# Causal masking by constant contraction rows for a quarter of each diagonal block, in a two-layer attention kernel

## The chip, the cores and the metric

One core of a Trainium2 chip. The metric is the device time in microseconds of one execution of the whole program. A core has TensorE (PE; its weight loads are listed apart as PEld), VectorE (DVE), ScalarE (ACT), GpSimd (POOL) and the sync engine (SP), which here only issues DMAs. ACT issues some DMAs too, in line with its own work.

## The reference

The input is x of shape (16, 512, 128): 16 sequences of 512 tokens. Layer 1 (function `layer0`) adds a gated attention and a mixture of experts to x. Layer 2 (function `layer1`) is the one that changes:

```
xn = layernorm(x)
q, k = rotary(xn @ Wq.T), rotary(xn @ Wk.T)      # 16 heads of 8
scores = q @ k.T * 8 ** -0.5, -inf where key > query
out = softmax(scores) @ v, then @ Wo.T
x = x + out + ffn(xn)                            # top-1 LoRA experts on a 128-512-128 network
```

What matters here is the causal mask: in each head's 512 x 512 score matrix, the four 128 x 128 blocks on the diagonal are half masked, the blocks on one side of them are left out.

## The kernel before, in words

All work for layer 2 is in `layer1`. q and k of each head are cut into three bf16 parts, and six products of parts (6 x 8 = 48 rows, `ROWS`) are stacked along the contraction in Q and K. The even head of a pair lies on partitions 0 to 47 and the odd one on 64 to 111, so the matmuls of two heads use different halves of the array's rows and run at the same time. Q and K are triple buffered by sequence.

The scores are computed twice. The first time (`maxima`, line 1256) query blocks are the stationary operand and VectorE takes row maxima (`rowmax`, lines 1527 to 1532) from the banks MB. These maxima go, in three bf16 parts, to rows 48 to 50 of Q beside rows of ones in K. The second time (`scores`, line 1301) key blocks are stationary with 51 rows of contraction, the result lies in TB (and GB in the drain), and ScalarE takes the exponential (line 1152). `values` (line 1325) multiplies it with V.

For each sequence there are four quads of heads, and each quad has five units in either computation (`MUNITS`, `TUNITS`). The first two units (n = 0, 1) hold the one 512-wide block row of two heads, with one diagonal block per head. The other three (n = 2, 3, 4) hold two blocks per head, each with a diagonal block. I call them single and double units. So a sequence has 20 units for the maxima and 20 for the scores, 8 single and 12 double of each.

After a unit's products, `masked` (line 1279) adds -1e30 to its diagonal blocks by four more matmuls (line 1292): for each of two halves of the 128 rows and for each of two banks (heads), an identity of 64 rows times 64 rows of the mask. In `maxima` the first half's mask matmul spans all 128 columns of each diagonal block and the second spans 64 (in a double unit 256 and 128 columns in one instruction). In `scores` it is the other way round, 64 and then 128. The two banks' matmuls of a half use different row halves of the array and run together.

The order of the work is written out by hand: every engine's program goes through turns (one per sequence) of 20 steps k. In each step TensorE issues one unit of maxima, one unit of scores, and then a piece of other work (`general`, lines 1343 to 1400: projections, feed-forward; or `values`). A unit of maxima may only begin when the row maxima of the unit before are done (`max_ok`); a unit of scores when the exponential of the one before is done (`exp_ok`). In step 14 ScalarE issues `load_heads` (lines 1122 to 1131), which first waits until the stores of the attention output (`store_heads`, line 1117, among them that of step 11) have landed. Only then come the two activations `hid` (line 1246) for which TensorE's feed-forward output (line 1436) waits. GpSimd splits q and k (lines 945 to 960), SP stores the parts (line 917) and loads the stacks with 24 DMAs (line 933). After the last turn a hand-written drain runs the remaining 22 units of maxima and 47 of scores.

At the start of the layer, VectorE writes a row of ones (line 1503), SP sends it to memory (line 970), waits for it, and loads it by two DMAs (line 974) into three rows of each half of K.

Of the kernel before, what the change touches and what calls it, by code (L numbers as in the profile page):

```python
# [14 lines left out]
BF16 = mybir.dt.bfloat16  # L15
# [4 lines left out]
P = 128  # L20
NSEQ, S, D = 16, 512, 128
NT = S // P
EPS = 1e-5
MASKED = -1e30
# [6 lines left out]
BUCKETS = 32  # L31
BIASW = P + S
# [4 lines left out]
NH, DH = 16, 8  # L37
# [27 lines left out]


def past(value):

    return value > 0
# [41 lines left out]

def layer0(nc, resid, x_d, prm0_d, cst0_d, cst, skew_d, for_layer1, lora_w):
    with ExitStack() as ctx:
# [7 lines left out]
        identf = cst("ident")  # L121
        identb, selb = sb("identb0", [P, P], BF16), sb("selb", [P, HID], BF16)


# [32 lines left out]
                                                                 sem("skew_in"), sem("bias_ok"))  # L157
        made = sem("made")
        const_ok, rstd_ok, xn_ok = sem("const_ok"), sem("rstd_ok"), sem("xn_ok")
# [30 lines left out]
        @block.sync  # L190
        def _(sp):
            def skewed_bias(sp):
                sp.wait_ge(rows_ok, 2)
                sp.dma_start(skew_d[:, :], rows[:, :]).then_inc(skew_out, 16)
                sp.wait_ge(skew_out, 16)

                sp.dma_start(bias[:, :], bass.AP(tensor=skew_d, offset=P - 1, ap=[[BIASW - 1, P], [1, S]])
                             ).then_inc(skew_in, 16)

            def turn(sp, s, on):  # L200
                if s.i == 1:

                    lo = atc["sel"][0]
                    sp.dma_start(cst_t[0:BUCKETS, 0:lo], cst0_d[0:BUCKETS, 0:lo]).then_inc(hot_in, 16)
                    sp.dma_start(cst_t[:, lo:wc], cst0_d[:, lo:wc]).then_inc(cst0_in, 16)
                if s.i == 2:
                    skewed_bias(sp)

                if past(2 * (s.i - 1)):
                    sp.wait_ge(ln_chain.sem, 2 * (s.i - 1))  # L210
                sp.dma_start(resid[:, bass.ds(s.i * S, S)].rearrange("p (t d) -> p t d", d=D),
                             x_d[bass.ds(s.i, 1), :, :].rearrange("s (t p) d -> p (s t) d", p=P)
                             ).then_inc(x_in[s.par], 16)
            over_sequences(sp, turn, 2, 1)

        @block.gpsimd
# [337 lines left out]
        def _(dve):  # L554
# [108 lines left out]
            def weights_made(dve):  # L663
                dve.wait_ge(cst0_in, 16)
                dve.wait_ge(rest_in, 16)
                nc.vector.tensor_copy(identb[:, :], identf).then_inc(made, 1)
                nc.vector.tensor_copy(selb[:, :], cst0("sel")).then_inc(made, 1)

                nc.vector.tensor_copy(lora_w[:, :], prm("lora_b")).then_inc(made, 1)

            def turn(dve, s, on):
# [89 lines left out]
def layer1(nc, resid, cst, prm, cst1, out_d, scratch, lora_w):  # L761
# [6 lines left out]
    QPART, KPART = (0, 0, 0, 1, 1, 2), (0, 1, 2, 0, 1, 0)  # L768
    ROWS = 6 * DH
    SCALE = DH ** -0.5  # L770
    VW = 16
    qk_d, o_d, r_d, ones_d = scratch
    with ExitStack() as ctx:
# [52 lines left out]
        max_chain, quad_max_chain = Chain(sem("max_chain"), 3), Chain(sem("quad_max_chain"), 3)  # L826
        ones_out, ones_in = sem("ones_out"), sem("ones_in")

# [138 lines left out]
        def _(sp):  # L967

            sp.wait_ge(dset_ok, 1)
            sp.dma_start(ones_d, parts[0:1, 0, 0, :]).then_inc(ones_out, 16)  # L970
            sp.wait_ge(ones_out, 16)
            for half in range(2):
                lo = 64 * half + ROWS
                sp.dma_start(K[lo:lo + 3, :, :, :].rearrange("p b g n -> p (b g) n"),
                             bass.AP(tensor=ones_d.tensor, offset=0, ap=[[0, 3], [0, 3 * NH // 2], [1, S]])
                             ).then_inc(ones_in, 16)

# [55 lines left out]
        def _(pool):  # L1033
            nc.gpsimd.memset(halfneg[:, :], -0.5).then_inc(set_ok, 1)
            def constants_made(pool):

                pool.wait_ge(xn_ok, 1)
                nc.gpsimd.memset(V[:, :, :, :, :], 0.0).then_inc(set_ok, 1)
                pool.wait_ge(set_ok, 2)
                nc.gpsimd.memset(V[:, :, :, :, DH:DH + 1], 1.0).then_inc(set_ok, 1)  # L1040
                nc.gpsimd.memset(low[:, :, :], 0.0).then_inc(set_ok, 1)
                pool.wait_ge(set_ok, 4)
                pool.wait_ge(ones_out, 16)

# [211 lines left out]
        def _(pe):  # L1256
            def maxima(m, j, n):

                if m.i == j == n == 0:
                    pe.wait_ge(set_ok, 4)  # L1260
                    pe.wait_ge(dset_ok, 12)
                    pe.wait_ge(ones_in, 32)
                if j == 0 and n == 0:
# [7 lines left out]
                for i, (h, qt, lo) in enumerate(MUNITS[n]):  # L1271
                    rows, _, g = head(4 * j + h)
                    w = (qt + 1) * P
                    pe.matmul(banks[:, h % 2, lo:lo + w], Q[rows, m.par, g, qt * P:w], K[rows, m.par, g, 0:w],  # L1274
                              start=i < 2, stop=False, skip_group_check=True)

                masked(banks, MDIAG[n], "mask_qk", ((0, P), (P // 2, P))).then_inc(m_ps, 1)

            def masked(banks, at, name, halves):

                for half, (c0, c1) in enumerate(halves):
                    for bank in range(2):
# [18 lines left out]
            def scores(t, q, n):  # L1301
# [16 lines left out]
                for i, (h, kb, lo) in enumerate(TUNITS[n]):  # L1318
# [3 lines left out]
                              Q[rows, t.par, g, kb * P:S], start=i < 2, stop=False, skip_group_check=True)  # L1322
                masked(banks, TDIAG[n], "mask_kq", ((0, P // 2), (0, P))).then_inc(t_ps, 1)

# [177 lines left out]
        def _(dve):  # L1502
            nc.vector.memset(parts[0:1, 0, 0, :], 1.0).then_inc(dset_ok, 1)

            def constants_made(dve):
# [7 lines left out]
                nc.vector.memset(AVB[:, :], 0.0).then_inc(dset_ok, 1)  # L1513
                dve.wait_ge(dset_ok, 12)
                dve.wait_ge(set_ok, 4)
# [159 lines left out]
def program(nc, x_d, prm0_d, cst0_d, cst_d, prm1_d, cst1_d, out_d):  # L1675

    skew_d = nc.dram_tensor("bias_skew", (P, BIASW), F32)
    scratch = (nc.dram_tensor("qk_parts", (3, 2, 3, P, S), BF16).ap(), nc.dram_tensor("head_rows", (3, NH * 32, S), F32).ap(), nc.dram_tensor("recip_rows", (3, NH, S), F32).ap(),
               nc.dram_tensor("ones_row", (1, S), BF16).ap())
    with ExitStack() as ctx:  # L1680
# [7 lines left out]
        lora_w = ctx.enter_context(nc.sbuf_tensor("lora_w", [P, HID], F32))  # L1688
        layer0(nc, resid, x_d, prm0_d, cst0_d, cst, skew_d, (prm1, cst1), lora_w)
        layer1(nc, resid, cst, prm1, cst1, out_d, scratch, lora_w)  # L1690
# [47 lines left out]
def constants(np):  # L1738
# [9 lines left out]
    e = np.arange(E0)  # L1748
    before = np.broadcast_to(np.tile((e[None, :] < e[:, None]).reshape(-1), NT), (P, NT * E0 * E0))
    c0 = pack(np, CONSTS0, {"hot": hot, "sel": sel, "ones": np.ones((P, P), np.float32), "before": before})  # L1750
    c = pack(np, CONSTS, {"ident": np.eye(P, dtype=np.float32),
# [30 lines left out]
```

## Time and profile before

| what | us |
|---|---|
| median of 3 runs (range) | 1162.57 (1162.13 to 1168.66) |
| the profiled execution, its own time | 1168.35 |
| its span, first to last instruction | 1166.5 |
| PE busy | 1071.1 (92%) |
| DVE busy | 781.5 (67%) |
| ACT busy | 612.7 (53%) |
| POOL busy | 489.8 (42%) |

The span is what the trace's times are counted in; 1.85 us of the profiled time lie outside it. The layer that changes begins at about 368 us. A matmul's duration in the rows contains the time through the array, about 0.16 us, so successive matmuls overlap in the rows, and their cost is the distance from start to start.

### The profile page before, as it was taken

To read this page: it belongs to the slowest core of one execution; us is meant where nothing else is said; L and a number is where in the kernel's file an instruction comes from. 1 tells how busy PE (TensorE), PEld (TensorE's weight loads), DVE (VectorE), ACT (ScalarE), POOL (GpSimd) and SP (SyncE) were. 2 spreads that over 40 slices of the span, in tenths; PEclk is the share of its full clock that TensorE was granted. 3 is DMA by queue.
4 is the path that set the end of the run, shared out by engine and by line. 5 is a ranking of instruction groups with operands and counts; after the bars stand their busy time and mean duration, and the time that the engine had idled before them with its cause. 6 is when DMAs were issued, how large, how long until landed. Compare 5 with 4: busy or idle time off the path is not lost.

```text
span 1166.5 us, 24903 instructions
## 1 busy us (share of the span) xinstructions
PE 1071.1 (92%) x9936; PEld 614.8 (53%) x9936; DVE 781.5 (67%) x1615; ACT 612.7 (53%) x853; POOL 489.8 (42%) x476
## 2 busy tenths in 40 slices
PE   6999999999996676999999999999999999999883
PEld 3566666566564333545545545545555555555341
DVE  5787787887874476666667677676676676665540
ACT  3454554554551111665665666565665665655682
POOL 2453443543533063363373373470652652642110
PEclk9999999999998778999999999998999999999997
DMA  5000000000000422433533534533534434435122
GB/s 200 19 10 10 19 10 10 19 10 10 1 1 15 91 51 69 100 103 86 128 113 95 128 104 105 128 87 92 132 89 116 127 91 118 119 98 111 60 69 75
DMA packets 83391, 88.07 MB, mean 75 GB/s; under 512 B 11546, under 2 KB 65835, under 8 KB 83147
## 3 DMA queue, kind: packets, MB, share of 16 engines
q1 hardware_dynamic: 63978, 56.56, 21.4%
q10 hardware_dynamic: 19296, 29.91, 7.7%
q8 instruction: 79, 1.29, 0.5%
q14 instruction: 38, 0.30, 0.1%
HBM read 42.86 MB, written 34.41 MB: 66 GB/s over the span
## 4 chain that ended last, share of the span: by engine, by line
PE 47%; DMA 8%; DVE 6%; issue 2%; POOL 2%; ACT 2%; ACTq 1%; SPq 1%; POOLq 0%; DVEq 0%
PE l_AVB L1338 11%; PE l_MB L1274 8%; PE l_TB L1321 4%; PE l_X L1436 4%; PE l_GB L1388 4%; DMA head_rows<-l_avs 4%; PE l_MB L1292 3%; PE l_TB L1292 3%; DVE l_negmax L1527 2%; DVE l_negmax L1529 2%; DMA qk_parts<-l_parts 1%; PE l_GB L1359 1%; PE l_GB L1361 1%; PE l_X L1379 1%; DMA l_K<-qk_parts 1%
## 5 line engine op out<-in xcount | busy, mean ns | idle before, releaser
L1152 ACT ACTIVATE l_E<-l_TB 128x1024 f32<-128x1024 f32 x297 | 304.0, 1024 | 236.5 <-PE l_TB L1292 236.5
L1527 DVE TENSOR_REDUCE l_negmax<-l_MB 128x2 f32<-128x1024 f32 x124 | 151.7, 1223 | 113.4 <-PE l_MB L1292 112.9
L1529 DVE TENSOR_REDUCE l_negmax<-l_MB 128x2 f32<-128x768 f32 x124 | 118.7, 957 | 84.1 <-PE l_MB L1292 84.1
L1274 PE MATMUL l_MB<-l_K,l_Q 48*128 48x512 bf16 x992 | 123.5, 307 | 40.1 <-DMA l_K<-qk_parts 16.0
L1338 PE MATMUL l_AVB<-l_E,l_V 128*16 128x512 f32 (+3 forms) x2048 | 154.7, 436 | 1.8 <-ACT l_E L1152 1.7
L1274 PEld LDWEIGHTS l_MB<-l_K,l_Q 48*128 48x128 bf16 x992 | 33.7, 94 | 170.4 <-issue 47.8
L1053 POOL TENSOR_SCALAR l_mparts<-l_negmax 128x64 bf16<-128x64 f32 x15 | 5.8, 389 | 278.2 <-DVE l_negmax L1532 278.2
L1321 PE MATMUL l_TB<-l_Q,l_K 51*128 51x256 bf16 (+3 forms) x950 | 114.3, 297 | 0.8 <-ACT l_E L1152 0.8
L1532 DVE TENSOR_REDUCE l_negmax<-l_MB 128x4 f32<-128x1024 f32 x62 | 75.8, 1223 | 36.2 <-PE l_MB L1292 36.2
L1292 PE MATMUL l_MB<-l_mask_qk,l_identb 64*128 64x128 bf16 x620 | 94.5, 230 | 0.0
L226 POOL TENSOR_TENSOR l_rh<-l_rw,l_rr 128x512 f32<-128x512 f32 x64 | 80.7, 1273 | 30.6 <-DVE l_rw L622 30.6
L1338 PEld LDWEIGHTS l_AVB<-l_E,l_V 128*16 128x16 f32 x2048 | 51.8, 96 | 79.0 <-issue 59.7
L1436 PE MATMUL l_X<-params_sb,l_hid 128*128 128x128 f32 x512 | 84.2, 295 | 8.5 <-ACT l_hid L1246 7.1
L1292 PE MATMUL l_MB<-l_mask_qk_swap,l_ident_swap 64*128 64x128 bf16 x620 | 91.9, 230 | 0.0
L1292 PE MATMUL l_TB<-l_mask_kq,l_identb 64*128 64x64 bf16 (+1 forms) x594 | 88.7, 226 | 0.0
L1292 PE MATMUL l_TB<-l_mask_kq_swap,l_ident_swap 64*128 64x64 bf16 (+1 forms) x594 | 86.3, 226 | 0.0
L1436 PEld LDWEIGHTS l_X<-params_sb,l_hid 128*128 128x128 f32 x512 | 66.9, 195 | 21.3 <-ACT l_hid L1246 13.8
L1388 PE MATMUL l_GB<-l_xnT,params_sb 128*128 128x512 f32 x128 | 75.0, 672 | 0.0
L945 POOL TENSOR_TENSOR l_rope<-l_rope,consts_sb 128x1024 f32<-128x1024 f32 x30 | 70.5, 2351 | 3.1 <-DMA l_rope<-l_rope 3.1
L233 POOL TENSOR_SCALAR l_rstd<-l_mv 128x4 f32<-128x4 f32 x16 | 3.7, 229 | 155.3 <-DVE l_mv L684 155.3
L388 PE MATMUL G<-l_xnT,l_params 128*128 128x512 f32 x128 | 65.3, 613 | 2.0 <-DVE l_uq L694 2.0
L427 PEld LDWEIGHTS Y<-l_params,l_hs 128*128 128x128 f32 x512 | 61.0, 191 | 11.4 <-issue 10.6
(196 smaller groups left out, 2261.3 us busy)
## 6 DMA issues: line engine op xcount, KB each, us to landing
head_rows<-l_avs ACTq DMA_DIRECT2D x64, 256.0 KB, 2.5
qk_parts<-l_parts SPq DMA_DIRECT2D x32, 384.0 KB, 4.0
l_Q<-qk_parts SPq DMA_DIRECT2D x192, 64.0 KB
l_K<-qk_parts SPq DMA_DIRECT2D x192, 64.0 KB
l_rope<-l_rope SPq DMA_DIRECT2D x64, 128.0 KB, 2.5
resid<-x SPq DMA_DIRECT2D x16, 256.0 KB, 2.8
l_heads<-head_rows ACTq DMA_DIRECT2D x16, 256.0 KB, 3.9
l_normed<-recip_rows ACTq DMA_DIRECT2D x16, 256.0 KB, 3.4
```

What stands on the lines that cost most here:

```text
L226: nc.gpsimd.tensor_tensor(rh[:, c, :], rw[:, c % 2, :], rr[:, b.par, c, :], ALU.mult).then_inc(rh_ok, 1)
L945: tt(x, x, cst1.tile[:, 0:2 * S], ALU.mult).then_inc(rope_ok, 1)
L1152: nc.scalar.activation(E[:, buf, 1024 * n:1024 * n + 1024], banks[:, :, :].rearrange("p b c -> p (b c)"), ACT.Exp, scale=SCALE).then_inc(e ...
L1274: pe.matmul(banks[:, h % 2, lo:lo + w], Q[rows, m.par, g, qt * P:w], K[rows, m.par, g, 0:w], start=i < 2, stop=False, skip_group_check=True)
L1292: mm = pe.matmul(out, ident[lanes, :], rhs, start=False, stop=half == 1, skip_group_check=True)
L1321: pe.matmul(banks[:, h % 2, lo:lo + w], K[rows, t.par, g, kb * P:(kb + 1) * P], Q[rows, t.par, g, kb * P:S], start=i < 2, stop=False, skip ...
L1338: mm = pe.matmul(AVB[32 * h:32 * h + VW, kb * P:S], V[:, t.par, kb, 4 * q + h, :], E[:, buf, c:c + w], start=(kb == 0), stop=(kb == NT - 1))
L1388: pe.matmul(G[c % 2][:, :], prm("wi")[:, c * P:(c + 1) * P], xnT[:, :], start=True, stop=False)
L1436: mm = pe.matmul(X[:, i * P:(i + 1) * P], hid[:, c, i * P:(i + 1) * P], prm("wof")[:, c * D:(c + 1) * D], start=(c == 0), stop=(c == NC - 1))
L1527: last = red(negmax[:, m.par, 3, h:h + 2], banks[:, :, :], AX.X, ALU.max, negate=True)
L1529: red(negmax[:, m.par, 2, h:h + 2], banks[:, :, 0:384], AX.X, ALU.max, negate=True)
L1532: last = red(negmax[:, m.par, 1, 4 * j:4 * j + 4].rearrange("p (h b) -> p b h", b=2), banks[:, :, :].rearrange("p b (h n) -> p b h n", n=2 ...
```

## The change

Four constant rows are added to the stacks of both Q and K (`PRODUCTS` = 48, `ROWS` = 52), one for each tile of 128 tokens. In K, row t holds -1e30 for the keys in the late half of tile t. In Q, row t holds 1 for the queries in the early half of tile t. Their product masks the quarter of a diagonal block in which all queries are in the early half and all keys in the late half. What remains are two triangles of 64 x 64, so that each mask matmul now spans 64 columns of each diagonal block in both halves. The contraction is 52 rows for the maxima and 55 for the scores. The number of matmuls stays.

The rows (4 for K, then the 3 of ones, 4 for Q) come as part of layer 1's constants, are cast to bf16 by one VectorE copy in layer 1's second turn and stored to memory there. At the start of layer 2 SP issues four DMAs (7 rows into each half of K, 4 into each half of Q, each row 24 times 1 KB) with nothing to wait for; the row of ones, its round trip and the waits for it are gone.

```diff
+STEP_ROWS = NT + 3 + NT
...
-                    sp.dma_start(cst_t[0:BUCKETS, 0:lo], cst0_d[0:BUCKETS, 0:lo]).then_inc(hot_in, 16)
+                    sp.dma_start(cst_t[0:BUCKETS + STEP_ROWS, 0:lo], cst0_d[0:BUCKETS + STEP_ROWS, 0:lo]).then_inc(hot_in, 16)
...
+                if s.i == 4:
+                    sp.wait_ge(steps_made, 1)
+                    sp.dma_start(rows_d, step_rows[BUCKETS:BUCKETS + STEP_ROWS, :]).then_inc(steps_out, 16)
...
+                at = slice(BUCKETS, BUCKETS + STEP_ROWS)
+                nc.vector.tensor_copy(step_rows[at, :], cst0("hot")[at, 0:S]).then_inc(steps_made, 1)
...
-    ROWS = 6 * DH
+    PRODUCTS = 6 * DH
+    ROWS = PRODUCTS + NT
...
-            sp.wait_ge(dset_ok, 1)
-            sp.dma_start(ones_d, parts[0:1, 0, 0, :]).then_inc(ones_out, 16)
-            sp.wait_ge(ones_out, 16)
-            for half in range(2):
-                lo = 64 * half + ROWS
-                sp.dma_start(K[lo:lo + 3, :, :, :].rearrange("p b g n -> p (b g) n"),
-                             bass.AP(tensor=ones_d.tensor, offset=0, ap=[[0, 3], [0, 3 * NH // 2], [1, S]])
-                             ).then_inc(ones_in, 16)
+            for side, (stack, first, n) in enumerate(((K, 0, NT + 3), (Q, NT + 3, NT))):
+                for half in range(2):
+                    lo = 64 * half + PRODUCTS
+                    sp.dma_start(stack[lo:lo + n, :, :, :].rearrange("p b g n -> p (b g) n"),
+                                 bass.AP(tensor=rows_d.tensor, offset=first * S, ap=[[S, n], [0, 3 * NH // 2], [1, S]])
+                                 ).then_inc(rows_in[side], 16)
...
-                masked(banks, MDIAG[n], "mask_qk", ((0, P), (P // 2, P))).then_inc(m_ps, 1)
-            def masked(banks, at, name, halves):
-                for half, (c0, c1) in enumerate(halves):
+                masked(banks, MDIAG[n], "mask_qk").then_inc(m_ps, 1)
+            def masked(banks, at, name):
+                for half in range(2):
+                    c0, c1 = 64 * half, 64 * half + 64
...
-                masked(banks, TDIAG[n], "mask_kq", ((0, P // 2), (0, P))).then_inc(t_ps, 1)
+                masked(banks, TDIAG[n], "mask_kq").then_inc(t_ps, 1)
...
-            nc.vector.memset(parts[0:1, 0, 0, :], 1.0).then_inc(dset_ok, 1)
```

## Rows read from the trace of the kernel before

**Rows 1.** The page: the granted clock of TensorE in 40 slices of the span, in tenths.
```profile
PEclk9999999999998778999999999998999999999997
```

**Rows 2.** The chain of waits, whole span: start us, us, what.
```profile
470.22 1.09 PE l_X L1379 x8
...
779.46 1.09 PE l_X L1379 x8
...
828.30 1.09 PE l_X L1379 x8
...
872.49 1.09 PE l_X L1379 x8
...
916.69 1.09 PE l_X L1379 x8
...
1050.89 1.09 PE l_X L1379 x8
```

**Rows 3.** Timeline of PE, a double unit and a single one: start, us.
```profile
871.54 0.39 PE L1274 MATMUL l_MB<-l_K,l_Q 48*128 48x384 bf16 x4
871.77 0.27 PE L1292 MATMUL l_MB<-l_mask_qk,l_identb 64*128 64x256 bf16 x1
...
871.89 0.21 PE L1292 MATMUL l_MB<-l_mask_qk,l_identb 64*128 64x128 bf16 x1
871.94 0.38 PE L1321 MATMUL l_TB<-l_Q,l_K 51*128 51x384 bf16 x4
...
872.22 0.27 PE L1292 MATMUL l_TB<-l_mask_kq,l_identb 64*128 64x256 bf16 x1
872.42 1.16 PE L1379 MATMUL l_X<-params_sb,l_xnT 128*128 128x128 f32 x8
...
878.97 0.19 PE L1292 MATMUL l_TB<-l_mask_kq,l_identb 64*128 64x64 bf16 x1
...
879.01 0.21 PE L1292 MATMUL l_TB<-l_mask_kq,l_identb 64*128 64x128 bf16 x1
879.15 1.12 PE L1388 MATMUL l_GB<-l_xnT,params_sb 128*128 128x512 f32 x2
```

**Rows 4.** Groups by line and shape: a mask's weight loads (busy us, mean ns).
```profile
L1292 PEld LDWEIGHTS l_MB<-l_mask_qk,l_identb 64*128 64x128 bf16 x620 | 55.7, 97 | 9.3 <-issue 0.5
```

**Rows 5.** Timeline of DVE, the first and last of the row maxima spoken of.
```profile
871.07 0.41 DVE L1530 TENSOR_REDUCE l_negmax<-l_MB 128x2 f32<-128x256 f32 x1
...
907.72 1.22 DVE L1532 TENSOR_REDUCE l_negmax<-l_MB 128x4 f32<-128x1024 f32 x1 [0.16 <-PE l_MB L1292]
```

**Rows 6.** Line 1117's stores; then a timeline where one landed late.
```profile
DMA to landing us min/median/max: 2.0/2.5/8.9
1059.64 0.33 ACTq L1117 DMA_DIRECT2D head_rows<-l_avs  x1
...
1061.86 0.53 ACTq L1130 DMA_DIRECT2D l_denom<-head_rows  x1
...
1064.18 1.06 PE L1436 MATMUL l_X<-params_sb,l_hid 128*128 128x128 f32 x4 [2.01 <-ACT l_hid L1246]
```

**Rows 7.** The chain of waits in the drain; then the stretches: PE, PEld, DVE, ACT, POOL.
```profile
1074.15 0.17 PE l_MB L1292 x4
...
1125.30 0.19 PE l_GB L1292 x4
...
1130.00:1140.00 10.00, 8.27 (x118) 3.27 (x112) 0.55 (x1) 9.09 (x12) 0.00 (x0) 1.00 0.21 66
```

**Rows 8.** Timeline at the start of layer 2.
```profile
367.86 0.48 DVE L1503 MEMSET l_parts<- 1x512 bf16 x1 [0.67 <-PEq L113]
...
369.52 0.64 SPq L974 DMA_DIRECT2D l_K<-ones_row  x2
...
376.74 2.81 SPq L1026 DMA_DIRECT2D l_rope<-l_rope  x4
```

**Rows 9.** DMA queue from 368 to 376 us: packets, MB, share of 16 engines' time.
```profile
q1 hardware_dynamic: 152, 0.15, 10.7%
```

More of the change, by code:

```diff
@@ L109, in over_sequences, with layer0 @@
         turn(eng, Seq(i, n), [0 <= i - k < NSEQ for k in range(stages)])
-def layer0(nc, resid, x_d, prm0_d, cst0_d, cst, skew_d, for_layer1, lora_w):
+def layer0(nc, resid, x_d, prm0_d, cst0_d, cst, skew_d, for_layer1, lora_w, rows_d):
     with ExitStack() as ctx:
@@ L122, in layer0 @@
         identb, selb = sb("identb0", [P, P], BF16), sb("selb", [P, HID], BF16)
+        step_rows = sb("step_rows", [BUCKETS + STEP_ROWS, S], BF16)
         lat, lat_out = sb("lat", [P, S]), sb("lat_out", [P, S])
@@ L157, in layer0 @@
                                                                  sem("skew_in"), sem("bias_ok"))
-        made = sem("made")
+        made, steps_made, steps_out = sem("made"), sem("steps_made"), sem("steps_out")
         const_ok, rstd_ok, xn_ok = sem("const_ok"), sem("rstd_ok"), sem("xn_ok")
@@ L214, in _ @@
             over_sequences(sp, turn, 2, 1)
+            sp.wait_ge(steps_out, 16)
         @block.gpsimd
@@ L768, in layer1 @@
     QPART, KPART = (0, 0, 0, 1, 1, 2), (0, 1, 2, 0, 1, 0)
-    ROWS = 6 * DH
+    PRODUCTS = 6 * DH
+    ROWS = PRODUCTS + NT
     SCALE = DH ** -0.5
     VW = 16
-    qk_d, o_d, r_d, ones_d = scratch
+    qk_d, o_d, r_d, rows_d = scratch
     with ExitStack() as ctx:
@@ L826, in layer1 @@
         max_chain, quad_max_chain = Chain(sem("max_chain"), 3), Chain(sem("quad_max_chain"), 3)
-        ones_out, ones_in = sem("ones_out"), sem("ones_in")
+        rows_in = [sem("k_rows_in"), sem("q_rows_in")]
         def head(h):
@@ L1042, in constants_made @@
                 pool.wait_ge(set_ok, 4)
-                pool.wait_ge(ones_out, 16)
             def split_max(t):
@@ L1260, in maxima @@
                     pe.wait_ge(set_ok, 4)
-                    pe.wait_ge(dset_ok, 12)
-                    pe.wait_ge(ones_in, 32)
+                    pe.wait_ge(dset_ok, 11)
+                    pe.wait_ge(rows_in[0], 32)
+                    pe.wait_ge(rows_in[1], 32)
                 if j == 0 and n == 0:
@@ L1513, in constants_made @@
                 nc.vector.memset(AVB[:, :], 0.0).then_inc(dset_ok, 1)
-                dve.wait_ge(dset_ok, 12)
+                dve.wait_ge(dset_ok, 11)
                 dve.wait_ge(set_ok, 4)
@@ L1678, in program @@
     scratch = (nc.dram_tensor("qk_parts", (3, 2, 3, P, S), BF16).ap(), nc.dram_tensor("head_rows", (3, NH * 32, S), F32).ap(), nc.dram_tensor("recip_rows", (3, NH, S), F32).ap(),
-               nc.dram_tensor("ones_row", (1, S), BF16).ap())
+               nc.dram_tensor("stack_rows", (STEP_ROWS, S), BF16).ap())
     with ExitStack() as ctx:
@@ L1688, in program @@
         lora_w = ctx.enter_context(nc.sbuf_tensor("lora_w", [P, HID], F32))
-        layer0(nc, resid, x_d, prm0_d, cst0_d, cst, skew_d, (prm1, cst1), lora_w)
+        layer0(nc, resid, x_d, prm0_d, cst0_d, cst, skew_d, (prm1, cst1), lora_w, scratch[3])
         layer1(nc, resid, cst, prm1, cst1, out_d, scratch, lora_w)
@@ L1749, in constants @@
     before = np.broadcast_to(np.tile((e[None, :] < e[:, None]).reshape(-1), NT), (P, NT * E0 * E0))
+    tile, late = np.arange(S) // P, np.arange(S) % P >= P // 2
+    own = tile[None, :] == np.arange(NT)[:, None]
+    steps = np.concatenate([np.where(own & late, MASKED, 0.0), np.ones((3, S)), (own & ~late).astype(float)])
+    hot = np.concatenate([hot, np.pad(steps, ((0, 0), (0, BIASW - S))).astype(np.float32)])
     c0 = pack(np, CONSTS0, {"hot": hot, "sel": sel, "ones": np.ones((P, P), np.float32), "before": before})
```

## The prediction

> **What bounds the kernel now.** I read the page first. TensorE is busy 92% of the span and its granted clock stays high through nearly all of layer 2 [rows 1], but a busy TensorE only says where to look. Second the chain of waits. In layer 2 the projection of V (step 10 of each turn) recurs with a period of 44.20 us where nothing disturbs it, and 13 periods from turn 3 to turn 16 take 580.67 us, 44.67 each [rows 2]. The 0.47 above 44.20 come in a few turns, above all one of 48.84 us [rows 2]. Third the timeline of PE and of DVE over one undisturbed turn, to see what starts each of its 20 units of maxima:
>
> - In 8 of 20 the unit starts 0.05 to 0.06 us after VectorE finishes the row maxima of the unit before. The first shown ends at 871.48 [rows 5] and the next products start at 871.54 [rows 3]. Before the last shown, at 909.00 us, VectorE ends at 908.94 [rows 5].
> - In 3 VectorE had ended 0.08 to 0.10 before, so TensorE has only 0.03 to 0.05 us to give.
> - In 9 TensorE's own stream is the limit: it was busy with values, projections or feed-forward, once behind a wait on ScalarE.
>
> So the turn is a loop in which TensorE's maxima always count, and its scores and other work count only where VectorE isn't later.
>
> **What a mask matmul costs.** Two banks' mask matmuls run together, so a half costs one distance from start to start. In a double unit of maxima the 256-wide half takes 0.12 us (871.77 to 871.89) and the 128-wide one 0.05 (871.89 to 871.94) [rows 3]. Hence 128 columns cost 0.055 us, and narrowing the first half from 256 to 128 saves 0.055 to 0.06. I take 0.055. In the scores the second half is narrowed. After a 256-wide one the next weights-bound work starts 0.20 us later (872.22 to 872.42), after a 128-wide one 0.14 (879.01 to 879.15) [rows 3]: 0.055 again. In single units 128 columns become 64. A 64-wide pair takes 0.03 to 0.04 (878.97 to 879.01) [rows 3] against 0.055 to 0.06, so I take 0.027. For the second half of a single score unit, what a 64-wide pair leaves before a 128-row weight load isn't shown: nothing or 0.027; I take 0.027, as the distance followed the width from 256 to 128.
>
> The Trainium skill, "TensorE: Matmul & The Clock Gate", section "LDWEIGHTS (loading the stationary operand)", speaks against this: a load takes its columns over 1.2 GHz, however few its rows, so 107 ns for each 128-column identity. If that set the pace of the mask pairs, the columns saved would be worth nothing. The 64-wide pair here is followed by the next after 0.04 us.
>
> Four more rows of contraction cost nothing: 48 and 51 rows already lie within a half of 64, and the number of columns and instructions doesn't change. I keep the durations of the products.
>
> **The sum over a turn.**
> - Maxima: 12 double units by 0.055 and 8 single by 0.027 are 0.88 us. In every turn ScalarE issues `load_heads` and then makes `hid`, about 3 us in which TensorE's feed-forward waits; two double units fall beside it, 0.11 less. Left 0.77.
> - Scores: also 0.88 in all. They count before the 9 starts that are TensorE's (0.34 us, one of them through ScalarE's chain), in part before the 3 with little slack (0.03 + 0.05 + 0.03), and not at all before the 8 of VectorE. With rounding, 0.47. The other 0.41 become TensorE's wait for VectorE.
> - Together 1.24 us of 44.20. Bounds: 0.77 if VectorE is late everywhere, 1.76 if nowhere.
>
> Thirteen turns give 16.1 us (10.0 to 22.9). From 452 to 470 us, where only maxima run beside row maxima, I add 0.4. From 414 to 452 GpSimd's split of the second sequence and its DMAs set the pace: nothing.
>
> **The drain.** From 1066 to 1126 us the chain passes 25 mask groups of double units and 18 of single ones (from 1074.15 on 0.17 to 0.19 us for the double ones, the last at 1125.30) [rows 7], worth 25 x 0.055 + 18 x 0.027 = 1.9 us. Row maxima and exponentials stand close beside it; I take two thirds, 1.3 (0.6 to 2.1). Later ScalarE is busy 9.09 of 10 us [rows 7] and hides the masks.
>
> **The wait for the stored heads.** In step 14 ScalarE cannot issue the load before the store of step 11 has landed. Undisturbed the load is issued 0.50 us after the store of step 14 and some 7.2 us after that of step 11. Landings take 2.0 to 8.9 us [rows 6], as the stores share the DMA engines with the stacks' loads. In 5 of 13 turns the landing is late: the load comes 0.76, 1.27, 1.67, 1.15 and 2.22 us after the store instead of 0.50, the last shown (1059.64 to 1061.86) with TensorE idle 2.01 us [rows 6]. In two more it lands less than 0.1 us before it is needed. Behind the wait stand ScalarE's two `hid`, the next exponential, TensorE's feed-forward, and then everything. The change shortens TensorE's way to that point, while GpSimd's split (16 us) and the DMAs stay as long. Counted from the store of step 11 the way shrinks by 0.25 us, counted from step 3, where the split starts, by about 0.65. With 0.45 in between, 5 late turns lose 5 x 0.45 and the two near ones 0.8: 3.0 us given back. Bounds: 1.5, and 6 us where later waits also cost some clock.
>
> **The start.** The memset of 0.48 us on VectorE is gone, and LayerNorm's statistics start 0.4 us earlier [rows 8]. The copy added in layer 1 is as long a row, at most 0.5 us. The constant rows become 528 packets of 1 KB (22 rows by 24) instead of 144. The old ones went at (0.107 x 16 x 8 us) / 152 = 90 ns a packet [rows 9], each row on an engine of its own. If rows 0 to 3 of all four DMAs meet on the same engines, these have 96 packets, 8.6 us. They can start at about 369, before the 369.52 of now, and end by 378; the rotary swap, on the path, is issued from 376.74 [rows 8] on the same queue. So its landing may slip by 0 to 3 us; I take 0.3. In all +0.3 us (-0.8 to +3). In layer 1 SP's wait at turn 4 comes two turns after its copy and costs nothing, and the store of 11 KB lies before prefetched x loads. If the copy were late, x of sequence 4 would be late by as much, with more than 10 us of cover.
>
> **Sum.** 16.1 + 0.4 + 1.3 - 3.0 - 0.3 = 14.5 us. The profiled execution took 1168.35 (span 1166.5 and 1.85 around it), so it would take 1153.9. It was a long one: the median of the runs shown is 5.8 lower, about as much as its late landings and the half clock after them cost. I suppose that a run of the median has fewer of them; its masks are the same. From 1162.57 I get **1148**.
>
> **Rivals.**
> - *TensorE is the limit nearly everywhere.* For it: 92% busy. Against it: 8 starts at VectorE's heels. Gain 22.9 + 0.4 + 2.1 - 2 = 23.4, time 1139. Chance 0.10.
> - *Only the maxima count, and the landing takes more.* For it: the 0.03 to 0.05 us of slack are at the resolution of the view, and in late turns everything from step 3 to 14 is lost. Gain 10.0 + 0.4 + 0.6 - 4 - 0.3 = 6.7, time 1156. Chance 0.20.
> - *The weight loads set the pace of the mask pairs.* A load is recorded with 97 ns [rows 4], more than 64 columns last, and there are as many as before. Were each pair to wait for its own, the masks would cost the same as now and only the start would change: 1162.9. Against it: the 0.04 us between pairs [rows 3], and eight pairs of loads in a double block make 8 x 0.097 = 0.78 us, just the 0.89 - 0.11 that the block would take. Chance 0.05. The rule quoted above from the Trainium skill, "TensorE: Matmul & The Clock Gate", would bring this about.
> - *Slower, by the landing and the clock.* The turn of 48.84 us instead of 44.20, 4.6 more [rows 2], is one in which the load waited over a microsecond and TensorE went on at half clock, to be seen in the slice from 787 to 816 us [rows 1]. If TensorE arrives 0.65 us earlier, waits of 0.6 and 0.8 pass a microsecond too. The change is worth 17.5 us without the landing; it takes four more such turns to lose it, and seven to be slower by 1%. With five: 1162.6 - 17.5 + 23.2 = 1168. Only four turns would pass a microsecond by my count. Chance 0.04.
> - My forecast, with a gain of 9 to 20: 0.61.
>
> An effect under 1% (11.6 us) isn't told from none by a measurement of this kernel. Of my forecast's 0.61, 0.12 lies between 9 and 11.6 us of gain. So faster by over 1% has 0.10 + 0.49 and the upper end of the second rival, 0.05: 0.64. Slower by over 1% has 0.03, the rest is 0.33. The range leaves out the last two rivals and the ends: 1139 to 1158.
>
> **What would show it.** The period from one V projection to the next should be 42.7 to 43.2 us where undisturbed; the chain's mask groups 0.11 (double) and 0.06 (single) for now 0.17 and 0.09. VectorE's starts should govern 11 or more of 20 units, and ScalarE's load should be late in seven or more turns. The first products of layer 2 should start within 1 us of 413.7. I am wrong if the second pair of masks still comes 0.09 us or more after the first, if the period falls by less than 0.9 or more than 1.6 us, or if late loads and half clock take more than 6 us.

## The result, and the profile after

| what | before | after |
|---|---|---|
| median of 20 runs each, us | 1162.12 (1158.01 to 1172.77) | 1156.26 (1151.3 to 1164.11) |
| ratio | 1 | 0.995 [0.9932, 0.9968] |
| the profiled execution, us | 1168.35 | 1154.99 |
| its span, us | 1166.5 | 1153.2 |

The kernel is 5.9 us faster, 0.5%, where I had forecast 14.5 us from the median then shown. That is less than the 1% that my chances called a difference. A second comparison, told below, gave 0.9914 [0.988, 0.9947], about 10 us. The profiled execution of before was a long one, so the 13.4 us between the two profiles is more than either comparison supports.

The page of the kernel after: busy time of each engine, then the granted clock in 40 slices.
```profile
PE 1043.6 (91%) x9920; PEld 602.4 (52%) x9936; DVE 781.4 (68%) x1615; ACT 613.0 (53%) x853; POOL 488.7 (42%) x476
...
PEclk9999999999999578799999999999999999999997
```
TensorE's busy time fell by 27.5 us, from 1071.1. That is not the gain: matmuls overlap in the rows, and much of it lies beside VectorE. The low slices lie at the start of layer 2, as in [rows 1], and are a little lower there; the single lower slice at 787 to 816 us is gone.

The chain of waits of the kernel after: the projection of V in step 10 of turns 3, 12, 13 and 16.
```profile
481.10 1.09 PE l_X L1393 x8
...
871.56 1.09 PE l_X L1393 x8
...
914.67 1.09 PE l_X L1393 x8
...
1044.40 1.09 PE l_X L1393 x8
```
The undisturbed period is 914.67 - 871.56 = 43.11 us, where [rows 2] have 44.20. The thirteen periods take 563.3 instead of 580.67. But the first row stands at 481.10, and in [rows 2] at 470.22: the changed kernel comes 10.9 us late into its turns. So the spans differ by +10.9 (up to turn 3), -17.4 (thirteen turns) and -6.8 (after the last projection, 115.6 before and 108.8 now), -13.3 together. The two last terms are masks and the disturbances of single executions, mixed; for the first my sum had 0.3.

The timeline of PE of the kernel after, one double unit and one single unit of the same turn.
```profile
870.95 0.22 PE L1306 MATMUL l_MB<-l_mask_qk,l_identb 64*128 64x128 bf16 x1
871.01 0.21 PE L1306 MATMUL l_MB<-l_mask_qk,l_identb 64*128 64x128 bf16 x1
871.07 0.38 PE L1335 MATMUL l_TB<-l_Q,l_K 55*128 55x384 bf16 x4
...
871.35 0.21 PE L1306 MATMUL l_TB<-l_mask_kq,l_identb 64*128 64x128 bf16 x1
...
871.49 1.16 PE L1393 MATMUL l_X<-params_sb,l_xnT 128*128 128x128 f32 x8
...
877.89 0.19 PE L1306 MATMUL l_TB<-l_mask_kq,l_identb 64*128 64x64 bf16 x1
877.93 0.19 PE L1306 MATMUL l_TB<-l_mask_kq,l_identb 64*128 64x64 bf16 x1
878.04 1.12 PE L1402 MATMUL l_GB<-l_xnT,params_sb 128*128 128x512 f32 x2
```
The masks do what was forecast. In the double unit of maxima the halves follow one another after 0.06 and 0.06 us (870.95, 871.01, 871.07), where [rows 3] have 0.12 and 0.05. In the scores what follows the 128-wide second half comes after 0.14 (871.35 to 871.49) instead of 0.20. The 64-wide pair of a single unit is followed by the next after 0.04 and by the projection after 0.11. Over the turn from 871 to 914 us VectorE's maxima govern the start of 11 of the 20 units, where it was 8.

In the drain the chain of waits of the kernel after has 0.11 to 0.13 for the double mask groups, for the 0.17 to 0.19 of [rows 7].
```profile
1097.02 0.11 PE l_TB L1306 x4
...
1098.23 0.13 PE l_MB L1306 x4
...
1124.52 0.13 PE l_GB L1306 x4
```

Where do the 10.9 us come from? The timeline of the kernel after, from the first rows of the program and from the start of layer 2.
```profile
15.60 0.27 DVE L662 TENSOR_SCALAR l_table_cols<-l_consts,l_params 32x128 f32<-32x128 f32 x1 [10.37 <-DMA l_consts<-consts]
...
372.94 0.70 SPq L988 DMA_DIRECT2D l_K<-stack_rows  x2
372.97 0.87 DVE L1648 BATCH_NORM_STATS2 l_st<-resid 128x6 f32<-128x128 f32 x4 [0.54 <-PEq L116]
373.69 0.71 SPq L988 DMA_DIRECT2D l_Q<-stack_rows  x2
...
381.52 2.81 SPq L1040 DMA_DIRECT2D l_rope<-l_rope  x4
...
386.82 1.23 DVE L960 TENSOR_TENSOR l_rope<-l_rope,consts_sb 128x1024 f32<-128x1024 f32 x1 [3.86 <-DMA l_rope<-l_rope]
```
Two things are new. VectorE waits 10.37 us at the very start for the first load of constants; its first product comes at 15.60 us, in before at 6.19. And the rotary swap, issued at 381.52 for the 376.74 of [rows 8], is used only 5.3 us later (386.82), in before 2.7 us. The statistics of layer 2 start at 372.97 instead of 368.28, and its first products at 419.0 instead of 413.7.

The queue of the kernel after, from the issue of the constant rows to that of the swap: packets, MB, share of 16 engines' time in the 9.5 us from 372 to 381.5.
```profile
q1 hardware_dynamic: 453, 0.45, 31.9%
```
Per packet that is 0.319 x 16 x 9.5 us / 453 = 107 ns. On average five of 16 engines were busy, and after 8.6 us about 90 of the 528 packets of 1 KB were still to go when the swap was issued into the same queue.

### The profile page after: what moved, and what is told of

Its sections match the earlier page's. It is cut to its first block, busy times and chain, and to the rows that moved or that the text cites. A ratio compares the mean times of both kernels' runs of the same rounds, so it can differ in the third digit from the quotient of the medians.

```text
span 1153.2 us, 24890 instructions
## 1 busy us (share of the span) xinstructions
PE 1043.6 (91%) x9920; PEld 602.4 (52%) x9936; DVE 781.4 (68%) x1615; ACT 613.0 (53%) x853; POOL 488.7 (42%) x476
## 4 chain that ended last, share of the span: by engine, by line
PE 41%; DMA 8%; DVE 7%; POOL 3%; issue 2%; ACT 2%; ACTq 2%; SPq 1%; POOLq 0%; DVEq 0%
PE l_AVB L1352 11%; PE l_MB L1288 8%; PE l_GB L1402 4%; PE l_TB L1335 4%; PE l_X L1450 4%; DMA qk_parts<-l_parts 2%; DVE l_negmax L1539 2%; DMA head_rows<-l_avs 2%; DMA l_K<-qk_parts 2%; PE l_MB L1306 2%; DVE l_negmax L1544 2%; PE l_TB L1306 2%; DVE l_negmax L1541 1%; PE l_GB L1375 1%; PE l_X L1393 1%
## 5 line engine op out<-in xcount | busy, mean ns | idle before, releaser
L1288 PE MATMUL l_MB<-l_K,l_Q 52*128 52x512 bf16 x992 | 123.2, 306 | 46.7 <-DMA l_K<-qk_parts 19.6
L1288 PEld LDWEIGHTS l_MB<-l_K,l_Q 52*128 52x128 bf16 x992 | 33.7, 94 | 179.5 <-DVE l_negmax L1542 52.8
L1335 PE MATMUL l_TB<-l_Q,l_K 55*128 55x256 bf16 (+3 forms) x950 | 113.7, 296 | 0.8 <-ACT l_E L1165 0.8
L1306 PE MATMUL l_MB<-l_mask_qk,l_identb 64*128 64x64 bf16 x620 | 80.6, 207 | 0.0
L1306 PE MATMUL l_MB<-l_mask_qk_swap,l_ident_swap 64*128 64x64 bf16 x620 | 78.0, 207 | 0.0
L1306 PE MATMUL l_TB<-l_mask_kq,l_identb 64*128 64x64 bf16 (+1 forms) x594 | 75.7, 204 | 0.0
L1306 PE MATMUL l_TB<-l_mask_kq_swap,l_ident_swap 64*128 64x64 bf16 (+1 forms) x594 | 73.2, 204 | 0.0
L436 PEld LDWEIGHTS Y<-l_params,l_hs 128*128 128x128 f32 x512 | 61.0, 191 | 11.4 <-issue 10.6
L436 PE MATMUL Y<-l_params,l_hs 128*128 128x128 f32 x512 | 66.5, 277 | 0.0
```

Source lines behind the costliest of these rows:

```text
L436: pe.matmul(Y[:, t * P:(t + 1) * P], hs[:, b.par, c, t * P:(t + 1) * P], prm("down")[:, c * D:(c + 1) * D], start=(t == c == 0), stop=Fals ...
L1306: mm = pe.matmul(out, ident[lanes, :], rhs, start=False, stop=half == 1, skip_group_check=True)
L1335: pe.matmul(banks[:, h % 2, lo:lo + w], K[rows, t.par, g, kb * P:(kb + 1) * P], Q[rows, t.par, g, kb * P:S], start=i < 2, stop=False, skip ...
```

## The experiments

My theory after seeing this: the masks are worth what I forecast, and the start costs some ten microseconds, most of it through a load of constants of 32 rows that the change made 43 long. Rivals: the gain of the masks is smaller (only the maxima count), the loads of the constant rows are the whole loss, or the late landing of the stored heads takes the gain back. They ran in three groups, each on a chip of its own and beside the kernel before, whose median there was 1168.6 us beside pad48, before_hot43, wide and by_buffer, 1166.69 beside m_only, t_only, load15 and before_hot45, 1168.47 beside the rest. A ratio is the one on record with its interval; it differs from the quotient of the two medians by up to 0.003. The medians of different groups are not compared.

**1. Only the size of the first load (pad48).** The changed kernel, with 48 rows in the first load instead of 43; the rows 43 to 47 are read and not used.
```diff
-                    sp.dma_start(cst_t[0:BUCKETS + STEP_ROWS, 0:lo], cst0_d[0:BUCKETS + STEP_ROWS, 0:lo]).then_inc(hot_in, 16)
+                    sp.dma_start(cst_t[0:48, 0:lo], cst0_d[0:48, 0:lo]).then_inc(hot_in, 16)
```


> The changed kernel, with the first load of layer 1's constants over 48 rows instead of 43 (rows 43 to 47 are zeros that nothing reads). Theory A: the 43-row load runs on one DMA engine, lands at 15.5 us and starts layer 2 some 5 us late. 48 rows spread over 16 engines: VectorE's table product starts near 6.3 us instead of 15.6, layer 2 starts at 367.5 to 369 us instead of 372.9, and the time falls by 4 to 5 us, to about 0.991 of before. Rival B: the load is late because of its 33 more KB behind the parameters on shared queues; then 48 rows change nothing or make it a little later, ratio 0.995 or above.

Measured: 1152.43 us, ratio 0.9848 [0.9815, 0.9882]. Its timeline:
```profile
6.39 0.27 DVE L662 TENSOR_SCALAR l_table_cols<-l_consts,l_params 32x128 f32<-32x128 f32 x1 [0.69 <-DMA l_params<-params]
...
364.94 0.87 DVE L1648 BATCH_NORM_STATS2 l_st<-resid 128x6 f32<-128x128 f32 x4 [0.54 <-PEq L116]
...
373.49 2.81 SPq L1040 DMA_DIRECT2D l_rope<-l_rope  x4
...
379.61 1.23 DVE L960 TENSOR_TENSOR l_rope<-l_rope,consts_sb 128x1024 f32<-128x1024 f32 x1 [4.29 <-DMA l_rope<-l_rope]
```
With five more rows VectorE starts 9 us sooner: the wait now ends with another load, at 6.39. Layer 2 starts at 364.94, some 3 us ahead of what I had expected; why isn't shown. With this one number mended the change is worth 1.5%, more than the 0.991 that I had expected, and the interval holds the 0.9875 (1148 / 1162.57) of my forecast. The swap is still used 6.1 us after its issue, so that part of the loss is another.

**2 and 3. The same number in the kernel before (before_hot43, before_hot45).** The load of constants has 43 or 45 rows instead of 32, and nothing else changes.
```diff
-                    sp.dma_start(cst_t[0:BUCKETS, 0:lo], cst0_d[0:BUCKETS, 0:lo]).then_inc(hot_in, 16)
+                    sp.dma_start(cst_t[0:43, 0:lo], cst0_d[0:43, 0:lo]).then_inc(hot_in, 16)
```


> The kernel before, with nothing changed but 43 rows in that load instead of 32. Theory A: layer 2 starts about 5 us later (372 to 373) and the time is 1.004 of before. Rival B: 11 more rows cost at most 0.5 us, ratio 1.000.

> The kernel before with 45 rows in the first load of constants. Theory A (the number of engines is the largest up to 16 that divides the number of rows: 15 for 45, one for 43): VectorE's table product starts at 6.2 to 7 us, although two rows more are loaded than in the version with 43, where it started at 15.2. Rival B (more bytes behind the parameters): 15 us or later.

Measured: with 43 rows 1176.5 us, 1.0065 [1.0034, 1.0097], slower; with 45 rows 1172.12 in its one run. The first product of VectorE, with 43 rows:
```profile
15.24 0.27 DVE L653 TENSOR_SCALAR l_table_cols<-l_consts,l_params 32x128 f32<-32x128 f32 x1 [10.05 <-DMA l_consts<-consts]
```
and with 45:
```profile
8.18 0.28 DVE L653 TENSOR_SCALAR l_table_cols<-l_consts,l_params 32x128 f32<-32x128 f32 x1 [2.35 <-DMA l_params<-params]
```
The 8.18 misses the 6.2 to 7 that I had expected, but it isn't the load of constants that VectorE waits for there. The load itself, its size and its time from issue to landing, in the kernel before, in before_hot45 and in pad48:
```profile
l_consts<-consts SPq DMA_DIRECT2D x1, 96.0 KB, 3.4
...
l_consts<-consts SPq DMA_DIRECT2D x1, 135.0 KB, 3.8
...
l_consts<-consts SPq DMA_DIRECT2D x1, 144.0 KB, 4.0
```
For the 43 rows (129 KB) the view has no landing, but VectorE waits for it until 15.24, 14 us after the issue at 1.22. It is not the amount: 45 and 48 rows carry more than 43 and land 10 us sooner. The Trainium skill, "DMA: Bandwidth & Descriptors", section "Why a DMA increments its semaphore by 16 and not by 1", states that such a transfer is spread over as many engines as the largest number up to 16 that divides the slowest dimension of both its sides. By this 32 and 48 rows go to 16 engines, 45 to 15, and 43, a prime, to a single one. The trace agrees about the 43: in the kernel before with 43 rows the packets from 14.9 to 17 us, around that landing, took 6.5% of 16 engines' time, as much as one engine has. Its queues there (packets, MB, share):
```profile
q10 hardware_dynamic: 7, 0.04, 4.3%
q1 hardware_dynamic: 8, 0.02, 2.2%
```
Between 15 and 16 engines no row here decides, as 3.4, 3.8 and 4.0 us follow the size too.

The cost stays until layer 2. Its statistics start at 372.97, 373.10 and 372.69 us in the three profiles with 43 rows, mean 372.9, and at 364.9 to 368.3 in the eleven others, mean 366.2: 6.7 us, against the 0.65% (7.6 us) of this comparison.

**4. The constant rows without the narrow masks (wide).** As pad48, but with the masks as wide as before, so that only the loading of the rows and four more rows of contraction remain.
```diff
-                masked(banks, MDIAG[n], "mask_qk").then_inc(m_ps, 1)
+                masked(banks, MDIAG[n], "mask_qk", ((0, P), (P // 2, P))).then_inc(m_ps, 1)
...
-                masked(banks, TDIAG[n], "mask_kq").then_inc(t_ps, 1)
+                masked(banks, TDIAG[n], "mask_kq", ((0, P // 2), (0, P))).then_inc(t_ps, 1)
```


> The changed kernel with the 48-row load, but with the mask matmuls as wide as before (the quarter is then masked twice). Only the constant rows and their loads are left of the change. Theory A: the turn is 44.2 us again, the rotary swap of the first sequence lands 2.6 us later than before, ratio 1.002. Rival C: four more rows of contraction cost something themselves (or save something elsewhere): the turn is then away from 44.2 by over 0.1 us.

Measured: 1173.16 us, 1.0013 [0.9978, 1.0047]. Its chain of waits:
```profile
876.11 1.09 PE l_X L1392 x8
...
920.30 1.09 PE l_X L1392 x8
```
The period is 44.19, that of before to 0.01: four more rows of contraction cost nothing, and the whole fall of the period belongs to the width of the masks.

**5 and 6. Narrow masks in one computation only (m_only, t_only).** As pad48, the narrow masks only in the maxima, or only in the scores; the other keeps the widths of before.
```diff
-                masked(banks, TDIAG[n], "mask_kq").then_inc(t_ps, 1)
+                masked(banks, TDIAG[n], "mask_kq", ((0, P // 2), (0, P))).then_inc(t_ps, 1)
```
(m_only; t_only widens `mask_qk` instead, as in the first two lines of the diff of wide.)

> The 48-row version with only the masks of the maxima narrowed; those of the scores are as wide as before. By my sum over a turn the maxima are worth 0.77 us, so the undisturbed turn is 43.4 us (44.18 before, 43.10 with both). Rival: the maxima are worth all that the change brings, since VectorE is late everywhere: 43.1.

> The 48-row version with only the masks of the scores narrowed. By my sum the scores are worth 0.47 us where TensorE is the limit: the undisturbed turn is 43.7 us. From the 1.08 measured with both and if the maxima have their 0.77, the scores alone give 0.3 to 0.4: 43.8. Rival: VectorE's slack is gone only when the maxima are narrowed too, then the two alone add up to more than both together.

Measured: maxima alone 0.9939 [0.9915, 0.9964], scores alone 0.9986 [0.9956, 1.0015]. The chain of waits of the kernel with narrow maxima:
```profile
867.71 1.09 PE l_X L1392 x8
...
911.21 1.09 PE l_X L1392 x8
```
and with narrow scores:
```profile
741.45 1.09 PE l_X L1392 x8
...
785.24 1.09 PE l_X L1392 x8
```
Periods of 43.50 and 43.79. Against 44.19 the maxima are worth 0.69 and the scores 0.40, and their sum is the 1.08 of both to 0.01. The ratios agree less well: 0.6% and 0.1% beside the 1.5% of pad48, which ran on another chip. So a single column of the maxima is worth nearly twice one of the scores, as the loop with VectorE has it.

**7. The constant rows in two goes (by_buffer).** As pad48, but at the start of layer 2 only the rows of buffer 0 are loaded (176 packets); those of buffers 1 and 2 are issued behind the swap of the second sequence, and TensorE waits for them ahead of its first use.
```diff
+            constant_rows(0, 1, rows_in)
...
+                    if a.i == 1:
+                        constant_rows(1, 3, more_rows_in)
...
+                if m.i == 1 and j == n == 0:
+                    pe.wait_ge(more_rows_in[0], 32)
+                    pe.wait_ge(more_rows_in[1], 32)
```


> The changed kernel with the 48-row load, and the constant rows loaded in two goes: at the start of layer 2 only for the first of the three buffers (176 packets instead of 528), the rest behind the swap of the second sequence. Theory A: the first swap lands after 2.1 to 2.5 us instead of 4.67 and the time is 2 to 3 us below that of the 48-row load alone. Rival D: the swap's delay is made good by the stores and loads behind it, so the time is the same within 0.5 us; or the second go delays the second sequence, and it is slower.

Measured: 1153.25 us, 0.9855 [0.9826, 0.9884]. Its timeline:
```profile
374.05 2.81 SPq L1045 DMA_DIRECT2D l_rope<-l_rope  x4
...
376.73 1.23 DVE L961 TENSOR_TENSOR l_rope<-l_rope,consts_sb 128x1024 f32<-128x1024 f32 x1 [1.24 <-DMA l_rope<-l_rope]
```
The swap is used 2.7 us after its issue, as in before, where pad48 has 6.1. So the slip is the constant rows ahead of it in the queue: that is shown. The first products start at 411.6 for pad48's 413.9. But the time is that of pad48 within the intervals, not the 2 to 3 us less that I had expected, so what the slip is worth at the end isn't resolved. The lead is not lost in the second sequence, to which the other 352 packets moved: it is 3.0 us at the projection of V of turn 3 and 5.0 at the last one. In this one execution it goes in what follows, which takes 114.6 us for pad48's 110.2.

**8. The changed kernel and the one before, once more (after_again, before_again).** Both unchanged; the second has a single run.

> The changed kernel as it is, beside its repairs: layer 2 starts 4 to 8 us later than in the versions with 48 rows, ratio 0.992 to 0.997, 5 to 11 us above the 48-row version.

> The kernel before, once more with a profile: is its layer 2 start at 368.3 us, 3.3 later than in the 48-row version, a mark of the kernel or of that execution, whose granted clock fell twice before 35 us? I expect 365 to 369, and 365 if the clock doesn't fall.

Measured: 1159.13 us, 0.9914 [0.988, 0.9947]; the kernel before 1167.86 in its one run. Layer 2 starts at 373.10 in the first and at 367.3 in the second, the projection of V of turn 3 at 485.16 and 473.13. So the late start is the kernel's and not the execution's. The gain here is 10 us, and 6 in the comparison of the result; the intervals overlap, and whether the difference is more than scatter isn't shown.

**9 to 11. The load of the stored heads one step later (load15, before_load15, best).** `load_heads` is issued in step 15 and not 14, so that ScalarE's two `hid` come ahead of it: in pad48, in the kernel before, and in by_buffer (best).
```diff
-                    if k == 14 and on[4]:
+                    if k == 15 and on[4]:
```


> The 48-row version with ScalarE's load of the stored heads issued in step 15 instead of 14, behind the two activations for which TensorE's feed-forward waits. If the late landings and the 1.2 us of issuing before these activations cost what I took them for, no activation waits for a landing any more, the undisturbed turn falls by 0.6 us or more (to 42.5 or below) and the disturbed ones vanish: 8 us or more below the 48-row version. Rival: TensorE then waits for VectorE instead, in the unit behind, and the undisturbed turn stays within 0.2 us of 43.1; only the disturbed turns, 1 to 4 us in all, are won.

> The kernel before with only the load of the stored heads moved to step 15. If the load in step 14 costs the same with wide masks: undisturbed turn 43.5 us or below and ratio 0.99 or below. Rival: it costs only the late landings: turn 44.0 to 44.2, ratio 0.996 to 1.0.

> 48-row load, constant rows in two goes, load of the stored heads in step 15. If the three add up: undisturbed turn as in the version with the load in step 15 alone, first products of layer 2 at 411 to 412, ratio 0.975 to 0.98. If the two goes bring nothing in the end, the same time as the version with the load in step 15, within its interval.

| kernel | us | ratio | period, us |
|---|---|---|---|
| before_load15 | 1151.64 | 0.984 [0.98, 0.988] | 43.46 |
| load15 | 1139.72 | 0.9785 [0.9756, 0.9813] | 42.31 |
| best | 1136.29 | 0.9709 [0.9665, 0.9754] | 42.30 |

The chain of waits of load15:
```profile
860.14 1.09 PE l_X L1393 x8
...
902.45 1.09 PE l_X L1393 x8
```
and of the kernel before with this edit:
```profile
863.52 1.09 PE l_X L1379 x8
...
906.98 1.09 PE l_X L1379 x8
```
The edit takes 0.7 to 0.8 us off each undisturbed period in either kernel: before, ScalarE issued its DMAs (0.5 to 0.6 us each) and waited while TensorE's feed-forward stood behind `hid`. In the kernel before it takes away the disturbed periods too: the thirteen from turn 3 to turn 16 take 0.2 us more than thirteen undisturbed ones, where before has 6.3 and before_again 4.2 (load15 has 0.6 and best 3.6). The feed-forward's eight matmuls with `hid` take 1.16 us in load15 and 1.84 in the kernel after, where the second `hid` comes while they wait. The masks are then worth 43.46 - 42.31 = 1.15 a turn, about the same. `best` is 2.9% faster than the kernel before. That its two goes of constant rows help isn't shown: load15 and best ran on different chips, and their profiled spans are 1137.6 and 1137.3.

## Why the prediction was wrong, step by step

**The failed step is "The start".** I put down +0.3 us with bounds of -0.8 and +3. Measured is some 11: the projection of V of turn 3 starts at 481.0 and 485.2 in the two profiles of the changed kernel, mean 483.1, and at 472.1 on the mean of four profiles of the old kind (before, before_again, before_hot45, before_load15). The prediction looked at the memset, the copy, the store and the four loads of constant rows, but not at the first line of the diff, the load that grew from 32 to 43 rows. The parts:
- *The first load, about 6 us, not costed at all.* The old kernel with 43 rows reaches this point at 477.7, 5.6 later than the others; the changed one with 48 rows is 5.4 sooner than with 43. At the start of layer 2 it is 6.7. I had taken it that layer 1 costs nothing, without asking whether the load's landing was already the last thing that VectorE's first product waits for.
- *The swap's landing, 2.6 to 4.5 us where I took 0.3 of 0 to 3.* From issue to use it is 2.7 us in the old kernels and in both with two goes, and 5.3 to 7.2 in the other seven (5.3 and 6.6 in the two profiles of after, 6.1 in pad48, 6.6 in wide). My working had the right pieces: rows 0 to 3 on the same engines, 96 packets on each. It failed in the price of a packet, 107 ns and not 90, and in taking the loads as done before the swap. They start with the layer and the swap is issued 8.6 us behind them, not long enough for 96 x 0.107 = 10.3. By the working itself the loads ended at 378, 1.3 us behind the swap's issue at 376.74; the 0.3 has no reason beside it.
- *The second sequence, about 3 us, unforeseen.* From the first products of layer 2 to the projection of V of turn 3 it is 59.7 us on the mean of the same four old ones, and 62.0 and 63.7 in the two profiles of after. Pad48 is 5.6 later than the old kernels at turn 3, more than its swap explains. "From 414 to 452 GpSimd's split of the second sequence and its DMAs set the pace: nothing" was right of the masks, but the DMAs became slower. From the issue of the second sequence's store of K to the landed stack it is 17.0 us on the mean in the kernels without constant rows and 21.4 in the others. The chain of waits of the kernel after shows its two pieces:
```profile
441.78 7.89 DMA qk_parts<-l_parts
...
453.49 7.99 DMA l_K<-qk_parts
```
and of the kernel before in its second profile:
```profile
434.67 5.95 DMA qk_parts<-l_parts
...
445.36 7.41 DMA l_K<-qk_parts
```
Why is open. In the slow ones a packet of 16 KB from an instruction queue (0.9 to 1.5 us on one DMA engine) falls into the store of q, in two of them (t_only and after_again) only at its end, and in the old kernels it comes as the store ends or after it. Whether that is a cause wasn't tried.

**"The sum over a turn" was right in mechanism, and a little too large.** Forecast 1.24 a turn, measured 1.08 to 1.10: maxima 0.69 (0.77), scores 0.38 to 0.40 (0.47). Over 13 turns that is 14.0 us for 16.1. The bounds of 0.77 and 1.76 held, and eleven starts of VectorE's were as forecast. The 64-wide pair of single units leaves its 0.027 before the next load, as I had chosen.

**"The wait for the stored heads" did not come.** I let 3.0 us be given back by seven or more late loads. Counted beyond 0.5 us behind the store, the load was late in 4 turns in each of the two profiles of after, by 1.4 and 2.0 us in all. In the four profiles of old kernels with the load in step 14 (before, before_again, before_hot43, before_hot45) it was late in 5, 7, 7 and 9 turns, by 4.6, 4.5, 6.8 and 6.2. The landings of the kernel after, of all stores of `store_heads`:
```profile
DMA to landing us min/median/max: 2.0/3.1/7.8
```
Here the landings are as long as in [rows 6], but the long ones fell less often where ScalarE waits. It isn't the narrower masks, as wide has 4 late turns with 2.1 us too. All seven profiles with constant rows and the load in step 14 have it by amount, if not by number of turns: 0.9 to 3.9 us in all. With it go the disturbed periods. Beyond thirteen undisturbed ones the thirteen take 4.2 to 11.0 us more in the four old profiles and -0.9 to 3.6 in the seven (the first period of the thirteen is about 1 us short in most, old or new, hence the negative number). In these turns the granted clock fell to the lower of its two levels (0.5, which is 1.2 GHz) in three of the four, in the kernel before at 792.3 us, in a wait of 2.19 us of TensorE for `hid`, and in none of the seven. So this term had the wrong sign. What in the constant rows does it stays open.

**The drain** was forecast 1.3. What follows the last projection takes 110.2 us on the mean of the six kernels with both masks narrow (107.4 to 114.6) and 113.4 of the six with wide ones (110.8 to 115.7): 3.1, in ranges that overlap. That holds the 1.3 and doesn't confirm it.

**The rivals.** "TensorE is the limit nearly everywhere" asked for 1.76 a turn, and 1.08 came. "Slower, by the landing and the clock" asked for more turns at half clock, and none came. "Only the maxima count, and the landing takes more" gave 1156, which is what came, but by neither of its reasons: the scores count (t_only), and the landing took nothing. "The weight loads set the pace" is refuted by the period and the 0.04 us between pairs. The Trainium skill, "TensorE: Matmul & The Clock Gate", section "LDWEIGHTS (loading the stationary operand)", gives such a load its 128 columns over 1.2 GHz, 107 ns; here two pairs of loads pass in 0.12 us (870.95 to 871.07), so it did not set their distance.

**The sum again.** Take the mean of the two profiles of the kernel before and of the two of the kernel after. The span falls from 1166.3 to 1155.1 us. The late start takes 11.4, the thirteen periods give 18.2 (579.6 and 561.4) and what follows gives 4.4 (115.0 and 110.6). Of the 18.2 the masks are 14.0, and 4.2 are disturbances that did not occur, where I had forecast 3.0 more of them. The two comparisons say 5.9 and about 10. The forecast's own 14.5 lies in what pad48 shows on its chip, 1.5%, 17.8 us [13.8, 21.6], but in part by luck: pad48 is still 5.6 us late at turn 3, and the 3.0 us of late loads never came.

## What to carry to other kernels

Read every line of a diff that changes a transfer's size, also one far from the change's purpose, and ask which wait of the profile ends with that transfer: here 11 more rows in a load ahead of everything cost some 6 us, more than a third of the 16 or so that the masks gave. Where a first load is on the path, choose its row count for how it spreads, and try it with a few rows more. Price loads that "wait for nothing" by their packets on the busiest engine, and see whether they end before the next transfer on the path is queued behind them.

## What I had not expected of the hardware

- A load of 43 rows of 3 KB let VectorE start at 15.24 to 15.76 us; one of 45 rows landed 3.8 us after its issue and one of 48 after 4.0, and VectorE started at 8.18 and 6.39, then behind another load.
- Broadcast rows of 1 KB packets took 107 ns each and kept five of 16 engines busy on average, so that 0.5 MB went at 48 GB/s and held up a swap behind it by 2.6 to 4.5 us.
- The kernels with constant rows had fewer late landings and disturbed turns, with wide masks too (beyond thirteen undisturbed periods -0.9 to 3.6 us for 4.2 to 11.0). Why isn't shown.
